# Attention kernel: next queries projected behind the second score set, all transposed banks last, PSUM banks moved

**Profile.** How to read it: one execution, slowest core, us unless ns; L and a number is a source line. 1 busy time by engine, 2 the same in 40 slices (tenths; PEclk the granted TensorE clock), 3 DMA queues, 4 the chain that set the end, 5 groups by cost and what they waited for, 6 DMA issues and landing times.

```text
span 393.0 us, 7567 instructions
## 1 busy us (share of the span) xinstructions
PE 366.0 (93%) x2580; PEld 270.8 (69%) x2580; DVE 313.1 (80%) x1038; ACT 268.0 (68%) x794; POOL 301.6 (77%) x300
## 2 busy tenths in 40 slices
PE   2568899999999999999999999999999999999996
PEld 1455677786777777777777777777777777655674
DVE  2766788882899899999999999888788879665984
ACT  2276677772777777777777777777777888635881
POOL 2398878884799998899999988899999999601541
PEclk9998999996999999999999999999999999999999
DMA  8100000000100000010000000200000000300001
GB/s 244 59 0 3 0 2 1 2 28 1 55 1 2 0 2 3 24 47 11 3 2 1 2 3 27 93 16 2 3 0 2 0 3 0 108 2 0 27 28 53
DMA packets 11497, 8.42 MB, mean 21 GB/s; under 512 B 1570, under 2 KB 10308, under 8 KB 11460
## 3 DMA queue, kind: packets, MB, share of 16 engines
q1 hardware_dynamic: 10884, 7.49, 6.1%
q10 hardware_dynamic: 576, 0.46, 0.4%
HBM read 4.54 MB, written 1.05 MB: 14 GB/s over the span
## 4 chain that ended last, share of the span: by engine, by line
PE 57%; ACT 25%; DVE 13%; DMA 2%; issue 1%; ACTq 0%; DVEq 0%
PE by L864 18%; PE s L847 17%; ACT PR L408 9%; PE bx L820 7%; DVE KL L614 6%; ACT QH L389 5%; ACT KH L393 4%; ACT PT L417 3%; ACT VS L399 3%; PE pt L1020 2%; PE pt L1026 2%; PE pt L1021 2%; DMA yT<-in_L_attn_w_q_dram 2%; PE s L981 1%; DVE s L624 1%
## 5 line engine op out<-in xcount | busy, mean ns | idle before, releaser
L320 POOL TENSOR_SCALAR PR<-PR,rden 128x512 f32<-128x512 f32 (+3 forms) x256 | 274.2, 1092 | 38.3 <-DVE rden L636 38.3
L408 ACT ACTIVATE PR<-s,mn 128x512 f32<-128x512 f32 (+3 forms) x256 | 132.3, 529 | 58.7 <-DVE mn L624 58.7
L624 DVE CUSTOM_DVE_ANT_0 s<-s,pos_qk 128x512 f32<-128x512 f32 (+3 forms) x256 | 117.5, 521 | 3.1 <-PE s L847 3.0
L864 PE MATMUL by<-PT,VS 128*64 128x256 f32 (+3 forms) x512 | 78.1, 448 | 0.3 <-issue 0.3
L855 PE MATMUL pt<-ident,PR 128*128 128x128 f32 x512 | 66.5, 273 | 0.5 <-DVE logit L679 0.3
L855 PEld LDWEIGHTS pt<-ident,PR 128*128 128x128 f32 x512 | 59.6, 141 | 10.0 <-issue 1.7
L864 PEld LDWEIGHTS by<-PT,VS 128*64 128x64 f32 x512 | 34.8, 139 | 39.2 <-issue 32.8
L847 PE MATMUL s<-KH,QH 64*128 64x512 f32 (+3 forms) x256 | 47.0, 364 | 7.1 <-DVE KL L614 3.2
L408 ACT ACTIVATION_READ_ACCUMULATOR PR<-s,mn 128x1 f32 x256 | 52.7, 206 | 0.0
L417 ACT ACTIVATE PT<-pt 128x512 f32<-128x512 f32 (+2 forms) x96 | 40.5, 457 | 9.9 <-PE pt L855 9.9
L642 DVE COPY PT<-pt 128x512 f32<-128x512 f32 (+2 forms) x96 | 45.6, 503 | 1.3 <-PE pt L855 1.3
(11 more groups left out here) (183 smaller groups left out, 548.1 us busy)
## 6 DMA issues: line engine op xcount, KB each, us to landing
w_qk<-w_later SPq DMA_DIRECT2D x6, 256.0 KB, 2.3
yT<-in_L_attn_x_dram SPq DMA_DIRECT2D x4, 256.0 KB, 4.7
PR<-in_L_attn_x_dram SPq DMA_DIRECT2D x4, 256.0 KB, 4.0
yT<-in_L_attn_w_kv_up_dram SPq DMA_DIRECT2D x2, 384.0 KB, 5.3
w_v<-w_later SPq DMA_DIRECT2D x3, 256.0 KB, 2.5
out_dram<-VS SPq DMA_DIRECT2D x3, 256.0 KB, 2.3
w_later<-in_L_attn_w_out_dram SPq DMA_DIRECT2D x1, 512.0 KB
yT<-in_L_attn_w_q_dram SPq DMA_DIRECT2D x1, 384.0 KB, 6.1
```

The costliest lines, as they stand in the source:

```text
L320: last = nc.gpsimd.tensor_scalar(rows, rows, rden[i][:, col:col + 1], None, ALU.mult)
L408: last = nc.scalar.activation(PR[i][h][:, ROWS[j]:ROWS[j] + w], src[:, c0:c0 + w], ACT.Exp, scale=-1.0, bias=mn[i][:, col:col + 1], accum_ ...
L624: last = nc.vector.tensor_tensor_reduce(out=src[:, c0:c0 + w], in0=src[:, c0:c0 + w], in1=pos_qk[:, 512 - w:512], scale=1.0, scalar=3.0e38 ...
L864: last = mm(by[h * DH:(h + 1) * DH, j * P:T], VS[s][:, j, i * P + h * DH:i * P + (h + 1) * DH], PT[h][:, j, j * P:T], start=j == 0, stop=j ...
```

**Timings so far.**

- median of 3 runs: 393.79 us
- profiled execution, its own time: 395.96 us
- its span: 393.0 us
- PE busy: 366.0 us (93%)
- PE weight loads busy: 270.8 us (69%)
- DVE (VectorE) busy: 313.1 us (80%)
- ACT (ScalarE) busy: 268.0 us (68%)
- POOL (GpSimd) busy: 301.6 us (77%)
- PE busy from 150 to 300 us: 147.57 us (49.08 + 49.11 + 49.38), granted clock 1.00

**Computes.**

```python
# x: (4, 512, 128) fp32; 16 heads of 64; kv rank 128
xn = layernorm(x)
latent = xn @ w_kv_down;  k, v = split(latent @ w_kv_up);  q = xn @ w_q
att = softmax(causal(q @ k.T * 64 ** -0.5));  y = att @ v
ffn = top-1 of 8 experts: gelu((layernorm(xn) * s_e + b_e) @ w1_e + b1_e) @ w2_e + b2_e
out = x + y @ w_out + ffn
```

**Change tried.** In units 8 to 30 (`joined`), every engine follows a new order. TensorE: score sets 0 and 1, next queries, `pv`, score set 2, next values and next keys in one run, banks 0 to 4. The values are projected into `pt[1]` in place of `by`, and the five transposed banks go to `pt[0]`, `by`, `pt[1]`, `pt[0]`, `bx`. VectorE copies banks 0, 1 and 2 and ScalarE banks 3 and 4 (before: 0, 2, 4 and 1, 3). Other units are as they were.

```diff
--- before.py
+++ after.py
@@ -180,7 +180,16 @@
         TURNS = (((0, 3, 0),), ((1, 3, 0),), ((0, 2, 0), (0, 0, 384)), ((1, 2, 0), (1, 0, 384)), ((0, 1, 0), (1, 1, 256)))
         TURN_SET = (0, 0, 1, 1, 2)
 
-        tb_of = (pt[0], pt[1], pt[0], pt[1], by)
+
+        def joined(u):
+            return ROUND <= u < UNITS - 1
+
+
+        def tb_of(u):
+            return (pt[0], by, pt[1], pt[0], bx) if joined(u) else (pt[0], pt[1], pt[0], pt[1], by)
+
+        def vbank(u):
+            return pt[1] if joined(u) else by
 
 
         ROOTS = ((0, slice(0, TT)), (0, slice(TT, NT)), (1, slice(0, NT)))
@@ -396,7 +405,8 @@
 
                 act.wait_ge(s_v, n + 1)
                 j = TT // 2 * (k % 2)
-                nc.scalar.activation(VS[k // 2 % 2][:, j:j + TT // 2, :], by[:].rearrange("p (t c) -> p t c", c=2 * P),
+                nc.scalar.activation(VS[k // 2 % 2][:, j:j + TT // 2, :],
+                                     vbank(n - 1)[:].rearrange("p (t c) -> p t c", c=2 * P),
                                      ACT.Copy).then_inc(a_v, 1)
 
             def exps(u, k, n, h):
@@ -412,7 +422,7 @@
 
             def turned(u, k, m):
                 act.wait_ge(s_t, 5 * u + m + 1)
-                src = tb_of[m]
+                src = tb_of(u + 1)[m]
                 for h, j, c0 in TURNS[m]:
                     last = nc.scalar.activation(PT[h][:, 0:j + 1, j * P:(j + 1) * P],
                                                 src[:, c0:c0 + (j + 1) * P].rearrange("p (t c) -> p t c", c=P), ACT.Copy)
@@ -462,6 +472,20 @@
 
             def step(u, k, scores=True, turns=True, more=True):
                 kp = (k - 1) % ROUND
+                if joined(u):
+                    exps(u, k, 0, 0)
+                    high_queries_of(u + 1, 1 - k % 2)
+                    exps(u, k, 0, 1)
+                    exps(u, k, 1, 0)
+                    exps(u, k, 1, 1)
+                    values(u + 1, (k + 1) % ROUND)
+                    high_keys(u + 1, 1 - k % 2)
+                    exps(u, k, 2, 0)
+                    exps(u, k, 2, 1)
+                    turned(u - 1, kp, 3)
+                    turned(u - 1, kp, 4)
+                    late(u)
+                    return
                 if scores:
                     for h in range(2):
                         exps(u, k, 0, h)
@@ -613,11 +637,11 @@
                 dve.wait_ge(a_k, u + 1)
                 nc.vector.tensor_tensor(KL[i][:], bx[:], KH[i][:].bitcast(F32), ALU.subtract).then_inc(v_k, 1)
 
-            def minima(u, k, n):
+            def minima(u, k, n, heads=range(2)):
 
                 i = k % 2
                 dve.wait_ge(s_st, 3 * u + n + 1)
-                for h in range(2):
+                for h in heads:
                     src = sbank[(3 * k + n) % 2][h]
                     for j, c0 in SETS[n]:
                         w, col = P * (j + 1), COLS[h, j]
@@ -649,6 +673,22 @@
 
             def step(u, k, r, scores=True, turns=True, old=True, more=True):
                 i, kp, ko = k % 2, (k - 1) % ROUND, (k - 2) % ROUND
+                if joined(u):
+                    minima(u, k, 0)
+                    minima(u, k, 1, (0,))
+                    low_queries_of(u + 1, 1 - i)
+                    minima(u, k, 1, (1,))
+                    inverse(u, i, 0)
+                    keep(u - 2, 2 * (r if k >= 2 else r - 1) + ko % 2, ko // 2)
+                    minima(u, k, 2)
+                    inverse(u, i, 1)
+                    turned(u - 1, kp, 0)
+                    low_keys(u + 1, 1 - i)
+                    turned(u - 1, kp, 1)
+                    turned(u - 1, kp, 2)
+                    inverse(u, i, 2)
+                    aside(u)
+                    return
                 if scores:
                     minima(u, k, 0)
                     minima(u, k, 1)
@@ -826,13 +866,13 @@
                     last = mm(bx[:], w_qk[:, k % 2, w, :], xx[:, c], start=n == 0, stop=n == 2)
                 last.then_inc(s_k, 1)
 
-            def project_v(k):
+            def project_v(k, dst):
 
                 for t in range(TT // 2):
                     j = TT // 2 * (k % 2) + t
                     c = slice(k // 2 * T + j * P, k // 2 * T + (j + 1) * P)
                     for n, (xx, w) in enumerate(((xh, 0), (xh, 1), (xl, 0))):
-                        last = mm(by[:, 2 * P * t:2 * P * (t + 1)].rearrange("p (q c) -> p q c", q=2), xx[:, c],
+                        last = mm(dst[:, 2 * P * t:2 * P * (t + 1)].rearrange("p (q c) -> p q c", q=2), xx[:, c],
                                   w_v[:, :, w, :], start=n == 0, stop=n == 2)
                 last.then_inc(s_v, 1)
 
@@ -849,7 +889,7 @@
                 last.then_inc(s_st, 1)
 
             def turn(u, k, m):
-                i, dst = k % 2, tb_of[m]
+                i, dst = k % 2, tb_of(u + 1)[m]
                 for h, j, c0 in TURNS[m]:
                     for t in range(j + 1):
                         last = nc.tensor.transpose(dst[:, c0 + t * P:c0 + (t + 1) * P],
@@ -868,6 +908,39 @@
             def step(u, k, r, scores=True, turns=True, old=True, more=True):
                 kn, kp, ko = (k + 1) % ROUND, (k - 1) % ROUND, (k - 2) % ROUND
                 rn = r if k < ROUND - 1 else r + 1
+                if joined(u):
+                    pe.wait_ge(v_k, u + 1)
+                    pe.wait_ge(a_e, 6 * u - 2)
+                    scores_of(u, k, 0)
+                    pe.wait_ge(a_e, 6 * u)
+                    scores_of(u, k, 1)
+                    if kn < 2 and rn > 0:
+                        pe.wait_ge(d_wqk[kn], 16 * rn)
+                    pe.wait_ge(a_c, 2 * (u - 1))
+                    project_q(kn)
+                    pe.wait_ge(a_v, u + 1)
+                    pe.wait_ge(v_c, 3 * (u - 1))
+                    pv(ko)
+                    pe.wait_ge(a_e, 6 * u + 2)
+                    scores_of(u, k, 2)
+                    if kn == 0:
+                        pe.wait_ge(d_wv, 16 * rn)
+                    project_v(kn, pt[1])
+                    pe.wait_ge(v_q, u + 2)
+                    project_k(kn)
+                    pe.wait_ge(g_n, 3 * (u - 1) + 1)
+                    turn(u - 1, kp, 0)
+                    pe.wait_ge(v_n, u - 1)
+                    turn(u - 1, kp, 1)
+                    pe.wait_ge(g_n, 3 * (u - 1) + 2)
+                    pe.wait_ge(a_v, u + 2)
+                    turn(u - 1, kp, 2)
+                    pe.wait_ge(v_c, 3 * (u - 1) + 1)
+                    turn(u - 1, kp, 3)
+                    pe.wait_ge(g_n, 3 * (u - 1) + 3)
+                    pe.wait_ge(v_k, u + 2)
+                    turn(u - 1, kp, 4)
+                    return
                 if scores:
                     pe.wait_ge(v_k, u + 1)
                     if u > 0:
@@ -918,7 +991,7 @@
                     if u == 1:
                         pe.wait_ge(a_xnT, 3)
                         pe.wait_ge(v_xl, 3)
-                    project_v(kn)
+                    project_v(kn, by)
                     pe.wait_ge(v_q, u + 2)
                     project_k(kn)
                 if turns:
@@ -954,7 +1027,7 @@
             pe.wait_ge(v_xl, 1)
             project_q(0)
             columns()
-            project_v(0)
+            project_v(0, by)
             pe.wait_ge(v_cols, 1)
             pe.wait_ge(v_q, 1)
             project_k(0)
```

**Effect.** The kernel now needs 1.5% more time.

The kernel takes 400.53 us after the change (median, 399.55 to 400.80) beside 394.13 us before on the same chip (393.57 to 394.64): ratio 1.0153, 95% interval 1.0131 to 1.0174, slower by 6.4 us. The profiled execution has a span of 397.6 us, 4.6 more than before. No work was added, but 23 instructions moved from VectorE to ScalarE (ScalarE now copies bank 4 in place of bank 1): ScalarE's busy time rose by 8.3 us and VectorE's fell by 2.1. TensorE's misleads, since its ends are modelled.

The account below looks back on a forecast made before the run. TensorE, close to full, was taken as the bound: floor 8.99 us plus a stall of 0.24 to 0.35 gave middle 9.30 a unit. 23 x (9.30 - 9.33) = -0.7 us, with 0.2 added back, gave 393.3 us, range 389.5 to 397.

Parts of the forecast that it names:

- the new wait: On TensorE before the fifth bank, which goes into bx and waits for KL behind bank 0's copy: 0.24 us a unit, up to 0.35.
- the order: TensorE's new sequence in the changed units: no matmul, copy or exponential removed, and no cost booked for the sequence itself.
- the floor: TensorE's unit time if all 0.34 us of idle weight loads, waiting for KL, were won: 9.33 - 0.34 = 8.99 us.
- The end of KL: On VectorE, after bank 0's copy: 2.78 us after the keys' first weight load, where TensorE arrives at bank 4 after 2.54.
- the side work: VectorE's normalisation in some units, now ahead of the next minima: mostly absorbed by idle time, 0.2 us added back in all.
- The strongest way to the slower side: Bank 0's copy starts late because VectorE arrives late: 0.15 us more in each of 23 units, stall near 0.45, about 397 us.

**Why the prediction was wrong.**

**The outcome and its cause.** Forecast were 393.3 us (389.5 to 397) and a unit of 9.30 us; measured were 400.53 us and 9.61 us. The main cause of the loss is a new wait of TensorE: in the new order the last two transposed banks wait for VectorE, bank 4 for the low keys KL (which leave `bx`, its target) and bank 3 for the copy of bank 0 (whose PSUM bank it reuses), and KL itself stands behind that copy. With only that copy cut to a quarter the kernel took 391.42 us, 9.1 us less, and the unit fell from 9.61 to 9.25 us. With one more 0.56 us copy put ahead of KL it took 411.76 us (one execution), most units 0.54 to 0.57 us longer. With only KL cut to a quarter it took 394.53 us and 9.37 us a unit, since bank 3's wait for the copy stayed.

**The sum, as the runs give it.** The old order without a wait for KL (KL cut to a quarter in the kernel before) takes 9.14 us a unit, and the wait 0.18: 9.32. The new order without its wait (the copy of bank 0 cut to a quarter) takes 9.25, and the new wait 0.36: 9.61. So the change gained 0.18, lost 0.36 to the wait and 0.11 to the order itself, net 0.29 us a unit. Against the forecast unit of 9.30 us the miss of 0.31 is 0.15 in the floor, 0.11 in the order and 0.05 in the wait (0.36 for the 0.31 that lies between 8.99 and 9.30).

**Right: where the new wait stands.** The prediction named it: the fifth bank waits for KL, and VectorE writes KL only after it has copied bank 0. It was sized 0.24 us, up to 0.35; it measured 0.36. The end of KL was forecast 2.78 us after the keys' first weight load and came at 204.53 - 201.79 = 2.74, with errors that nearly cancel: bank 0 is readable 0.86 us after its first load (203.24 - 202.38), not 0.75, but the first transpose's load comes after 0.59 us, not 0.66, and VectorE's two instructions take less. What made the wait larger is that TensorE is ready sooner (2.45 us after the keys' first load with the copy cut short, not 2.54) and that the next load comes 0.11 us after KL's end (204.64). Bank 3's wait for the copy of bank 0 was not in the prediction. It is worth 9.37 - 9.25 = 0.12 us, but adds nothing to the whole, since bank 4 would wait for KL anyway; it only shows when KL is made early.

**Wrong: the floor.** The step that failed most was the floor, 9.33 - 0.34 = 8.99 us a unit, by which all the idle time of the weight loads could be won. It read 0.34 us of standing weight loads as 0.34 us of lost time. With KL cut short in the kernel before, 0.17 us of it stays, nothing waits for KL, and the unit is 9.14 us: 0.15 us above that floor. The idle time of the loads is not that of the matmuls they feed. The Trainium skill, TensorEngine Tiling (Array Packing), section Key Properties, says that changing the tiling mode drains TensorE. The trace is in line with it, in that loads stand still for 0.17 us where TensorE passes from 128x128 transposes to 64-row scores, but that gap is no proof: they also stand still for 0.18 to 0.29 us inside `pv`, where the shape stays 128x64.

**Wrong: the order was taken as free.** The prediction used the old sum of TensorE's work for the new order. Without any wait for KL the same work takes 9.25 us in the new order against 9.14 in the old. In the chains of waits the next values take 0.91 us for 0.71, the keys 0.69 for 0.79, and the rest is the same within 0.02 us, but those lengths run from modelled ends. By the starts of matmuls the extra time stands elsewhere: from the queries to `pv` are 287.57 - 286.67 = 0.90 us, where from the queries to the transposes were 207.18 - 206.38 = 0.80; the first two banks take 0.08 more and the keys 0.10 less. The new order has one more change of array shape per unit (scores, queries, `pv`, scores, values; before, scores went to `pv` directly). That this is what costs the 0.11 us fits the 0.10 us at that place, but it is not shown: no run changed the shape alone. Putting only the queries ahead of `pv` in the kernel before cost 0.8 us in all (394.87 beside 394.07, the interval from none to 1.3), there in a chain over ScalarE.

**Wrong sign: the side work.** 0.2 us was added back for VectorE's side work, since it would stand ahead of the next minima. In the kernel before it cost more: four units took 9.40, 9.58, 9.72 and 9.70 us, together 1.1 above 4 x 9.32. In the last three, 1.0 of it, side work ran until KL began: two with pieces of the second normalisation, the third with the choice of the expert. In the unit of 9.40 KL waited for KH, and why it took longer stays open. With KL cut to a quarter the four took 9.13, 9.14, 9.24 and 9.28 us, so most of the 1.1 came through KL. VectorE in the unit of 9.72 us of the kernel before (timeline, lines left out):

```profile
155.04 0.46 DVE L547 TENSOR_TENSOR nrm<-nrm 128x16 f32<-128x16 f32 x1
156.20 0.31 DVE L550 TENSOR_TENSOR nrm<-nrm 128x16 f32<-128x16 f32 x1
156.54 0.69 DVE L614 TENSOR_TENSOR KL<-bx,KH 128x512 fp32r<-128x512 f32 x1
```

After the change they stand behind KL and the copies, and every one of those units took 9.60 or 9.61 us. The 23 changed units thus lost 23 x 0.29 - 1.1 = 5.6 us. The two traces agree with it: from the first to the last changed unit are 215.43 us before and 220.96 after, 5.53 more. The spans differ by only 4.6, as the profiled execution before was 1.6 us slower in the unit from 84 to 101 us, ahead of the changed ones, where its granted clock was 0.80 beside 0.90 after, and 0.8 us faster until then. Measured in all were 6.4 us, with an interval of 5.2 to 6.9 us (0.0131 and 0.0174 of 394.13); the 0.8 us that 5.6 leaves are within it.

**The strongest way to the slower side** was a copy of bank 0 that starts late because VectorE arrives late, ending at 397. VectorE was never late: it stood idle ahead of that copy for 0.61 to 1.09 us in every changed unit. The copy waits for TensorE. The time came out slower because the old wait was worth less than booked (0.18 for 0.34 us), the order cost 0.11, and the new wait reached 0.36.

**What to carry to other kernels.**

When a result has to leave a PSUM bank that a later matmul overwrites, find the queue position of the instruction that drains it, not only the time at which its input is ready: here KH was ready at 203.40 and KL ran at 203.85, behind a copy. (No run put KL ahead of that copy, so what this would give is open: bank 3 needs the copy too.) Before booking idle time as gain, look at a place in the trace where the engine makes the same passage without any wait, and subtract what stands there too. A freed chain is worth only the wait it removed (0.18 us here), and a new order of a full engine can have a price of its own (0.11 us here).

**What the runs showed of the hardware that was not expected.**

- An idle gap of 0.17 us in the weight loads stands ahead of the scores even where they don't wait for KL, 0.37 us ahead of `pv` where it follows the 512-column projections, and 0.18 to 0.29 us inside `pv`. The loads' idle time overstated the wait: 0.34 us of it was worth 0.18.
- "issue" as the cause of idle time hid a real wait: 0.24 us before bank 4, which grew to 0.81 us with a 0.56 us copy ahead of KL, and went away with KL cut short.
- TensorE's busy time rose from 366.0 to 374.0 us with the same 2580 matmuls; with the copy of bank 0 cut short, in the same order, it was 366.8. So most of the difference was waiting, which the modelled ends cover.
